# Two layers of a cross-channel mixing in 8 row blocks: crossed halves left swapped until the row pass, quarter-array matmuls in some chunks, and some matrices made by ScalarE

### What is the reference?

```python
def conv(inputs, w, qw1, qw2, kw1, kw2, qdd, kdd):       # (1, 16, 1024, 1024), G = 1, I = 2, M = 16
    x = inputs.reshape(b, G, h // G, t, s)
    ret = einsum('BGMTS,GMN->BGNTS', x, w + eye(16))
    hq = einsum('BGMTS,BTGIM->BGITS', x, qw1)
    ret = ret + einsum('BGITS,BTGIM->BGMTS', hq, qw2)    # a 16x16 matrix for each row t
    hk = einsum('BGMTS,BSGIM->BGITS', x, kw1)
    ret = ret + einsum('BGITS,BSGIM->BGMTS', hk, kw2)    # a 16x16 matrix for each column s
    ret = ret + x * qdd[t] + x * kdd[s]                  # two more diagonals
    return ret.reshape(b, h, t, s)

x = conv(x, *layer0)
x = conv(x, *layer1)
```

### Which lines change?

S2's result is copied by two whole copies, so that the second half of the columns (WIDE to COLS) stays in X with its partition halves swapped. In three chunks of a block, and in ten of the last one, T2 also works in 64x64 quarters and writes swapped sums; these chunks are stored swapped, and put right after the launch, on the host. In the other chunks ScalarE crosses the swapped half of X into the output slot with two copies of 64x512, before the copies of T1, and VectorE adds T2's sum to that. VectorE's sums of T2 are now made by a whole chunk. Four of the sixteen S1 matrices are spread by ScalarE, with four scaled copies each. T2 of the first chunk is issued between the last groups of S2.

```diff
+ACT_S1 = (4, 6, 10, 14)
+DVE_S1 = (0, 2, 8, 12)
+QUARTERED = (4, 9, 14)
+QUARTERED_LAST = (1, 2, 4, 5, 7, 8, 10, 11, 13, 14)
-S2_COPIES = 3
+S2_COPIES = 2
+CROSSINGS = 2
...
+            if g // PER_CHUNK in quartered(k):
+                spread_quarter(engine, WB[:, g % SLOTS, 0:FEW * HALF], RT[:, 1, row:row + FEW], ready, FEW)
+            else:
+                spread_whole(engine, WB[:, g % SLOTS], RT[:, 1, row:row + FEW], ready)
...
             def s2_copies(k, g):
-                lower, upper, every = slice(0, HALF), slice(HALF, P), slice(0, P)
                 act.wait_ge(a_full, s2_groups(k) + g + 1)
-                for i, dst, src in ((0, every, every), (1, lower, upper), (1, upper, lower)):
+                for i in range(HALVES):
...
+            def s1_matrices(k, g):
+                act.wait_ge(b_full, s1_groups(k) + g - SLOTS + 1)
...
+                for a in range(PARTS):
+                    nc.scalar.activation(slot[:, :, a, :], RS[:, 0, INDEX * g:INDEX * (g + 1)], ACT.Copy,
+                                         scale=mask[:, a:a + 1]).then_inc(wb_act, 1)
+            def cross(k, o):
+                if o in quartered(k):
+                    return
+                if not (first(k) and o < OUT_SLOTS):
+                    act.wait_ge(stored[o % OUT_SLOTS], DMA * (CHUNKS // OUT_SLOTS * k + o // OUT_SLOTS))
+                lower, upper = slice(0, HALF), slice(HALF, P)
+                for dst, src in ((lower, upper), (upper, lower)):
+                    nc.scalar.activation(OUT[dst, o % OUT_SLOTS, :, WIDE:COLS, :],
+                                         rows_of(X, k, t2_chunk(o))[src, :, WIDE:COLS, :], ACT.Copy
+                                         ).then_inc(crossed, 1)
...
+                s1_matrices(k, SLOTS)
                 for g in range(GROUPS):
+                    if g + LAG + SLOTS in ACT_S1:
+                        s1_matrices(k, g + LAG + SLOTS)
                     s2_copies(k, g)
-                if more:
-                    for j in range(CHUNKS):
-                        t1_copies(k + 1, j)
+                act.wait_ge(a_done, t1_done(k + 1))
+                cross(k, 0)
+                for o in range(CHUNKS):
+                    if more:
+                        t1_copies(k + 1, o)
+                    if o + 1 < CHUNKS:
+                        cross(k, o + 1)
...
+            def add_rows(k, o):
+                dve.wait_ge(b_full, t2_groups(k) + PER_CHUNK * (o + 1))
...
+                for i in range(HALVES):
...
+                    other = place
+                    if i and o not in quartered(k):
+                        dve.wait_ge(crossed, crossings(k, o + 1))
+                        other = slot
+                    nc.vector.tensor_tensor(rows(slot), sums, rows(other), ALU.add).then_inc(b_done, 1)
...
             def t2(k, g):
-                pe.wait_ge(b_done, t2_done(k) + max(0, g - SLOTS + 1))
+                pe.wait_ge(b_done, t2_done(k) + HALVES * max(0, o - RING + 1))
+                if o in quartered(k):
+                    for r in range(FEW):
+                        for h in range(HALVES):
+                            for i in range(HALVES):
+                                at = WIDE * (inner + r)
+                                last = nc.tensor.matmul(
+                                    PB[HALVES * (o % RING) + i][part(h ^ i), at:at + WIDE],
+                                    matrix(WB[:, g % SLOTS], h, r),
+                                    rows_of(Y, k, t2_chunk(o))[part(h), (inner + r) // PAIR,
+                                                               WIDE * i:WIDE * (i + 1), (inner + r) % PAIR],
+                                    start=True, stop=True)
...
+                    if g >= GROUPS:
+                        t2(k, g - GROUPS)
```

More of the change, by code:

```diff
@@ L45 @@
 X_AT = (9, 11, 13)
+ACT_S1 = (4, 6, 10, 14)
+DVE_S1 = (0, 2, 8, 12)
+DVE_WB = len(DVE_S1) + ROWS // FEW // 2
+QUARTERED = (4, 9, 14)
+QUARTERED_LAST = (1, 2, 4, 5, 7, 8, 10, 11, 13, 14)
 PARAMS = 2 * RANK * CH + CH
@@ L108, in cross_conv_kernel @@
         PA = [ctx.enter_context(nc.psum_tensor(f"PA{i}", [P, BANK], f32)) for i in range(RING * HALVES)]
-        PB = [ctx.enter_context(nc.psum_tensor(f"PB{i}", [P, BANK], f32)) for i in range(RING * HALVES)]
-        FILLED = PA + PB
+        PBS = ctx.enter_context(nc.psum_tensor("PB", [P, RING * HALVES, BANK], f32))
+        PB = [PBS[:, i] for i in range(RING * HALVES)]
+        FILLED = [bank[:, :] for bank in PA + PB]
         x_loaded = [sem(f"x_loaded{j}") for j in range(CHUNKS)]
@@ L136, in cross_conv_kernel @@
         wb_even = sem("wb_even")
+        wb_act = sem("wb_act")
         wb_odd = sem("wb_odd")
+        crossed = sem("crossed")
         a_full = sem("a_full")
@@ L172, in wb_made, with s1_even_made, t2_even_made, act_made @@
             return groups // 2
+        def s1_even_made(k, g):
+            return DVE_WB * k + DVE_S1.index(g) + 1
+        def t2_even_made(k, g):
+            return DVE_WB * k + len(DVE_S1) + g // 2 + 1
+        def act_made(k, g):
+            return PARTS * (len(ACT_S1) * k + ACT_S1.index(g) + 1)
+        def quartered(k):
+            return QUARTERED_LAST if isinstance(k, int) and k == BLOCKS - 1 else QUARTERED
+        def crossings(k, o):
+            return CROSSINGS * ((CHUNKS - len(QUARTERED)) * k + sum(c not in quartered(k) for c in range(o)))
         def pair_place(k):
@@ L199, in by_columns, with spread_quarter @@
             return bank.rearrange("q (s a c) -> q s a c", s=NARROW, c=PAIR)
-        def spread_quarter(engine, dst, compact, ready):
-            shape = [P, CHUNK, PARTS, CH]
+        def spread_quarter(engine, dst, compact, ready, count=CHUNK):
+            shape = [P, count, PARTS, CH]
             r = compact.unsqueeze(2).broadcast_to(shape)
             m = mask[:, :].unsqueeze(1).unsqueeze(3).broadcast_to(shape)
-            engine.tensor_tensor(dst.rearrange("q (t a n) -> q t a n", t=CHUNK, a=PARTS), r, m, ALU.mult
+            engine.tensor_tensor(dst.rearrange("q (t a n) -> q t a n", t=count, a=PARTS), r, m, ALU.mult
                                  ).then_inc(ready, 1)
@@ L218, in s1_weights, with t2_weights @@
             spread_quarter(engine, WB[:, g % SLOTS], RS[:, 0, INDEX * g:INDEX * (g + 1)], ready)
-        def t2_weights(engine, g, ready):
+        def t2_weights(engine, k, g, ready):
             row = CHUNK * t2_chunk(g // PER_CHUNK) + FEW * (g % PER_CHUNK)
-            spread_whole(engine, WB[:, g % SLOTS], RT[:, 1, row:row + FEW], ready)
+            if g // PER_CHUNK in quartered(k):
+                spread_quarter(engine, WB[:, g % SLOTS, 0:FEW * HALF], RT[:, 1, row:row + FEW], ready, FEW)
+            else:
+                spread_whole(engine, WB[:, g % SLOTS], RT[:, 1, row:row + FEW], ready)
         block = ctx.enter_context(nc.Block())
@@ L267, in s_phase @@
                 else:
-                    for made in (wb_even, wb_odd):
-                        sp.wait_ge(made, wb_made(t2_groups(k - 1) + T2_GROUPS))
+                    sp.wait_ge(wb_even, DVE_WB * (k - 1) + DVE_WB)
+                    sp.wait_ge(wb_odd, wb_made(t2_groups(k - 1) + T2_GROUPS))
                 sp.wait_ge(wa_ready, s2_groups(k))
@@ L354, in t2_matrices @@
                 pool.wait_ge(b_full, t2_groups(k) + g - SLOTS + 1)
-                t2_weights(nc.gpsimd, g, wb_odd)
+                t2_weights(nc.gpsimd, k, g, wb_odd)
             def s_phase(k, more):
@@ L427, in s2_copies @@
             def s2_copies(k, g):
-                lower, upper, every = slice(0, HALF), slice(HALF, P), slice(0, P)
                 act.wait_ge(a_full, s2_groups(k) + g + 1)
-                for i, dst, src in ((0, every, every), (1, lower, upper), (1, upper, lower)):
-                    nc.scalar.activation(columns_of(block_of(X, k), dst, WIDE * i + NARROW * g),
-                                         by_columns(PA[HALVES * (g % RING) + i][src, :]), ACT.Copy
+                for i in range(HALVES):
+                    nc.scalar.activation(columns_of(block_of(X, k), slice(0, P), WIDE * i + NARROW * g),
+                                         by_columns(PA[HALVES * (g % RING) + i][:, :]), ACT.Copy
                                          ).then_inc(a_done, 1)
+            def s1_matrices(k, g):
+                act.wait_ge(b_full, s1_groups(k) + g - SLOTS + 1)
+                if first(k):
+                    act.wait_ge(mask_ready, 3)
+                    act.wait_ge(right_done, UNITS)
+                slot = WB[:, g % SLOTS].rearrange("q (t a n) -> q t a n", t=INDEX, a=PARTS)
+                for a in range(PARTS):
[11 more added lines that the diff above has]
+                                         ).then_inc(crossed, 1)
             def base(l):
@@ L515, in unit_place @@
                 part, i = u // RANK, u % RANK
-                return FILLED[u][:, :].rearrange("q (s n) -> q s n", n=CH), slice(QUARTER * part, QUARTER * (part + 1)), i
```

(63 more changed lines are left out.)

### What does the profiler show before the change?

One profiled execution on the slowest core, in us unless ns is written; L12 is line 12 of the kernel. 1 busy time (PEld: TensorE's weight loads), 2 busy tenths in 40 slices (PEclk: granted clock), 3 DMA queues, 4 the chain that ended last, 5 costly groups with the idle time before them and its releaser, 6 DMA issues.

```text
span 785.7 us, 42252 instructions
## 1 busy us (share of the span) xinstructions
PE 683.8 (87%) x18448; PEld 629.8 (80%) x18448; DVE 534.3 (68%) x801; ACT 393.0 (50%) x673; POOL 515.7 (66%) x456
## 2 busy tenths in 40 slices
PE   7468899797898999988999879988899899998997
PEld 2357789796797888978889878878788788897987
DVE  4375867577675857658675776657667486767978
ACT  7236763266432683338733575325743277334830
POOL 2257777666666677757776667666767677676843
PEclk9779999989999999999999999999999999999999
DMA  7981549934579438965298644894369842986036
GB/s 168 200 283 52 144 168 340 278 92 116 197 281 293 121 104 307 323 194 141 94 351 246 200 131 151 322 281 129 111 238 331 238 118 70 356 298 184 18 152 278
DMA packets 78566, 159.08 MB, mean 202 GB/s; under 512 B 42048, under 2 KB 43072, under 8 KB 76224
## 3 DMA queue, kind: packets, MB, share of 16 engines
q1 hardware_dynamic: 78408, 156.59, 62.5%
HBM read 87.22 MB, written 69.34 MB: 199 GB/s over the span
## 4 chain that ended last, share of the span: by engine, by line
PE 54%; DMA 12%; issue 11%; DVE 8%; SPq 7%; ACT 5%; POOL 2%; ACTq 0%; DVEq 0%; POOLq 0%
PE PB L704 16%; PE PB L672 13%; PE PA L691 13%; PE PA L654 12%; DMA X<-in_x_dram 11%; ACT X L432 4%; DVE OUT L565 4%; SPq L249 3%; DVE WB L214 2%; DVE Y L552 1%; POOL WA L206 1%; SPq L233 1%; SPq L240 1%; SPq L252 1%; SPq L245 1%
## 5 line engine op out<-in xcount | busy, mean ns | idle before, releaser
L422 ACT ACTIVATE Y<-PA 128x512 f32<-128x512 f32 (+1 forms) x256 | 146.2, 630 | 281.3 <-PE PA L654 281.2
L565 DVE TENSOR_TENSOR OUT<-PB,X 128x512 f32<-128x512 f32 x256 | 173.5, 686 | 145.9 <-PE PB L704 103.4
L704 PE MATMUL PB<-Y,WB 128*128 128x128 f32 x2048 | 267.0, 282 | 4.0 <-issue 3.8
L432 ACT ACTIVATE X<-PA 64x512 f32 (+3 forms) x384 | 232.9, 607 | 73.0 <-PE PA L691 64.5
L704 PEld LDWEIGHTS PB<-Y,WB 128*128 128x128 f32 x2048 | 243.2, 189 | 14.3 <-issue 5.6
L214 POOL TENSOR_TENSOR WB<-RT,mask 128x512 f32<-128x512 f32 x128 | 158.3, 1237 | 105.6 <-PE PB L704 99.6
L552 DVE TENSOR_TENSOR Y<-PB,Y 128x512 f32 (+1 forms) x256 | 164.8, 687 | 79.4 <-PE PB L672 58.8
L654 PE MATMUL PA<-X,WA 64*64 64x64 f32 x8192 | 163.7, 229 | 47.2 <-DMA X<-in_x_dram 23.7
L654 PEld LDWEIGHTS PA<-X,WA 64*64 64x64 f32 x8192 | 144.3, 141 | 67.4 <-DMA X<-in_x_dram 27.6
L206 POOL TENSOR_TENSOR WA<-RT,mask 128x512 f32<-128x512 f32 x128 | 144.9, 1136 | 58.9 <-PE PA L654 30.5
L672 PE MATMUL PB<-X,WB 64*64 64x128 f32 x4096 | 160.8, 277 | 21.8 <-issue 14.1
(11 more groups left out here) (30 smaller groups left out, 48.6 us busy)
## 6 DMA issues: line engine op xcount, KB each, us to landing
X<-in_x_dram SPq DMA_DIRECT2D x128, 512.0 KB, 5.6
out_dram<-OUT SPq DMA_DIRECT2D x128, 512.0 KB, 4.4
RT<-products SPq DMA_DIRECT2D x120, 128.0 KB, 3.2
products<-PROD SPq DMA_DIRECT2D x16, 128.0 KB, 7.3
Y<-in_right_dram SPq DMA_DIRECT2D x8, 128.0 KB, 8.6
X<-in_right_dram SPq DMA_DIRECT2D x8, 128.0 KB, 11.4
RT<-products SPq DMA_DIRECT2D x8, 96.0 KB, 4.7
QP<-in_rows_dram SPq DMA_DIRECT2D x8, 80.0 KB, 3.8
```

What stands on the lines that cost most here:

```text
L422: nc.scalar.activation(rows_of(Y, k, j)[:, :, WIDE * h:WIDE * (h + 1), :].rearrange("q a s c -> q a c s"), PA[HALVES * (j % RING) + h][:, ...
L432: nc.scalar.activation(columns_of(block_of(X, k), dst, WIDE * i + NARROW * g), by_columns(PA[HALVES * (g % RING) + i][src, :]), ACT.Copy). ...
L565: nc.vector.tensor_tensor(rows(OUT[:, o % OUT_SLOTS]), PB[g % SLOTS][:, :].rearrange("q (a c s) -> q a c s", a=FEW2, c=PAIR), rows(rows_of ...
L704: last = nc.tensor.matmul(PB[g % SLOTS][:, COLS * r:COLS * (r + 1)], WB[:, g % SLOTS, P * r:P * (r + 1)], rows_of(Y, k, t2_chunk(o))[:, (i ...
```

### What were the times without the change?

| | |
|---|---|
| median of 3 runs | 801.1 us (790.07 to 804.42) |
| the profiled execution | 787.47 us, span 785.7 us, granted clock 0.972 |
| TensorE busy, matmul / weight load | 683.8 us (87%) / 629.8 us (80%), 18448 instructions each |
| VectorE / ScalarE / GpSimd busy | 534.3 us (68%) / 393.0 us (50%) / 515.7 us (66%) |
| chain that ended last | PE 54%; DMA 12%; issue 11%; DVE 8%; SPq 7%; ACT 5% |
| data queue / instruction queue | 156.59 MB / 2.39 MB in 146 packets |

### What happened to the run time?

Slower: a run takes 1.5% more time than it did.

The changed kernel took 805.6 us, the median of 10 runs (799.18 to 814.53). In runs beside it the kernel before took 793.58 us (786.29 to 804.42), less than the 801.1 us of its first three. The ratio is 1.0151, 95% interval 1.0103 to 1.0199: slower by 1.5%, where 2.8% faster was forecast. The executions profiled lie farther apart than the medians, 787.47 us before (6.1 us under its median) and 813.04 us after (7.4 us over it), so the losses read from the two traces add up to 25.5 us where the medians differ by 12.0.

The account below looks back on a forecast made before the run. TensorE was taken to set the pace in the row pass of blocks 0 to 6. The terms summed as 21 - 6 - 2 + 8 + 5 = 26 us less, shaded to 22: 779 us, between 763 and 795.

Parts of the forecast that it names:

- The quartered T2 takes about 1.05 us, not 2.08: Row pass, blocks 0 to 6: quartering T2 saves about 1.0 us in each of 3 chunks of 7 blocks, 21 us.
- Twelve more pauses for fetching, at half a us: 6 us: TensorE, 96 more instructions in each of 31 chunks: twelve more instruction-fetch pauses at half a us, 6 us back.
- Loads and stores take 2 us more: Row pass of blocks 0 to 6: loads and stores, already near nine tenths busy, may take 2 us more.
- the 21 us forecast for the array: Row pass, blocks 0 to 6: about 1.0 us less TensorE time in each of 3 chunks of 7 blocks.
- One us a column pass from freer ScalarE and VectorE, 8 us: Column pass: fewer ScalarE copies and VectorE matrices, but both already wait for TensorE; only 1 us a block, 8 us less.
- The last block, 5 us less: Last block: half-size VectorE matrices save about 0.35 us in ten chunks, the earlier start some more; 5 us less.
- The crossing copies fit beside the T1 copies: Row-pass chunks: two crossing copies of about 0.6 us bring ScalarE to some 2.4 us of 3.1, and fit.
- The forecast's way to the other side: Blocks 0 to 6: late stores stop ScalarE, then TensorE, 1 us in 91 crossed chunks; about 819 us; over 2% slower 0.06.

### Why was the prediction wrong?

The main cause: TensorE is fed its instructions in blocks of 256, and a chunk with a quartered T2 and its T1 uses up a whole block in about 2.2 us, where the next block takes about 5 us to come. In the two traces, whose spans lie 25.5 us apart where the medians differ by 12.0, TensorE's pauses for instructions in the row passes of blocks 0 to 6 rose from 11.2 us to 54.9, far more than the 13.4 us that its busy time fell by. Taking the quarters out of those blocks alone, and keeping the rest of the change, took the kernel from 1.5% slower than the kernel before (805.6 us) to 1.1% faster (786.1 us, ratio 0.989, 0.981 to 0.997). Giving the old kernel the same number of instructions in the same chunks, with no less work, took it from 797.5 us to 821.1.

- **The quartered T2 takes about 1.05 us, not 2.08.** Nearly right: 1.17 us for 64 records at full clock. But 1.0 us less on the array was credited to the row pass as if the array set its pace in a quartered chunk; there it does not.
- **Twelve more pauses for fetching, at half a us: 6 us.** This is the step that failed. The reason was right, pauses at blocks of 256 instructions, and twelve more blocks did come (158 packets for 146). The term was sized by the number of added blocks; what counts is how fast each block is used. A whole T2 and T1 use 160 instructions in 3.1 us, 256 in 5.0 us, and the next block just arrives: 11 pauses in seven row passes. A quartered T2 and T1 use 256 in 2.2 us and leave nearly 3 us uncovered: 32 pauses, 43.7 us more in the trace, seven times the term. In the old kernel, where the added instructions saved no array time, they cost 23.6 us of median time, four times the term.
- **Loads and stores take 2 us more.** Not seen: TensorE's waits for loads were 23.7 us before and 19.5 after.
- **Nothing was set aside for the clock.** The grant fell in or behind each of the six standstills of over 2.5 us: after one of 4.21 us it was 0.57 over the 3.41 us in which the next whole T2 ran, 1.33 us over its usual 2.08. In the row passes of blocks 0 to 6 matmuls ran at 1.2 GHz, half of the full clock, for 17.0 us before and 46.4 after. Half of the difference, 14.7 us, is an estimate of what the lower clock cost. With it, the 21 us forecast for the array and some 7 us of T2 moved into the column pass left a fall of 13.4 us in busy time.
- **One us a column pass from freer ScalarE and VectorE, 8 us.** About right in size; the reason is not shown. The column passes took 296.3 us before and 297.4 after, but those after hold 8.3 us of T2, moved there from the row pass. Without it they are 7.2 us shorter, and 6.4 and 6.7 us shorter in the two runs of the changed kernel with fewer quarters. TensorE's waits for other engines in them fell from 14.1 us to 6.3, and 5.7 us of this were waits of S2 for GpSimd's matrices, where the early T2 now stands. So issuing T2 early may explain the gain as well as the freer engines do, and no run parts the two. TensorE's pauses for blocks remained: 24.8 us before, 29.1 after.
- **The last block, 5 us less.** Wrong: 35.4 us before, 36.2 after. VectorE's matrices at half size did take less, 0.48 us each. What the forecast left out is what else befell VectorE, which set the pace there before: with no quarters at all this stretch took 43.5 us in the changed kernel, with 14 whole matrices of VectorE at 1.40 us each, against 0.81 before. The quarters made that good and no more.
- **The crossing copies fit beside the T1 copies.** Right: ScalarE's busy time in the row passes rose from 137.9 to 242.7 us, and TensorE waited for its T1 copies for 0.4 us in all, as before. The forecast's way to the other side, a late store that stops ScalarE and through it TensorE, did not happen: in the row passes of blocks 0 to 6 ScalarE waited for no store. Nor does its price come out of its own numbers, as 91 chunks at 1 us on 779 us make 870 us and not 819. With no quarters and all chunks crossed the kernel took 792.8 us, ratio 0.998 (0.994 to 1.003): by its trace, the rest of the change gained some 7 us in the column passes and lost some 8 in the last row pass.

### What carries over to other kernels?

Before splitting a matmul into small tiles, count the engine's instructions a microsecond, weight loads included: where pauses for "issue" recur every 256 instructions, array time saved by more instructions is not gained. Size such a pause from the time that a block takes to come (about 5 us here) less the time in which the stage uses one up, not from the mean of the pauses that are already there. Here that makes 2.8 us in each of 21 chunks, 59 us as an estimate, where the trace showed 43.7 us more.

When a change moves work across the border of two stages, compare the stages without that work: the column passes seemed unchanged and were 7 us shorter. And when it moves an engine's work to another place in its order, ask what then runs beside it: VectorE's matrices, begun together with GpSimd's, took 1.40 us in place of 0.81.

### What did the runs show of the hardware?

- TensorE's instructions arrived one 16 KiB packet at a time, and a pause at a block's end lasted until 1.2 to 1.8 us after the packet's end. In the changed kernel, where TensorE paused so for over 0.6 us, medians of some 2.5 us passed from the first instruction of a block until the next packet began, 1.0 us in the packet, and 1.4 us from its end to the restart. The whole took a median of 4.8 us where the data queue was busy for a quarter to a half of the time, and 5.2 us where it was busy for over three quarters. So a longer fetch goes with data traffic, but no block was fetched without any, and what sets the rest no run here shows.
- The Trainium skill, page "Runtime: NRT & Kernel Launch", section "Instruction fetch mechanics", says that a sequencer fetches the next page while it executes the current one. The trace agrees with that order, with one packet for each block of 256, and adds that the fetch may take longer than the block lasts.
- A standstill can cost twice: here 4.21 us without a matmul at a full grant, and then 1.33 us more for the next T2 at a grant of 0.57.
- VectorE spread a whole 128x512 matrix in 0.68 us with GpSimd idle, and in 1.38 us (28 cases of the run without quarters) with GpSimd at work beside it for over 0.7 us.
